# Weight loads paced over batches, and token-major rows in the second experts and the final sum

### Which function is being tuned?

```python
# layer 0: x = x + xattn(x, ctx, 16 heads); x = x + FFN0(norm(x))
#   FFN0: 8 experts, top 1:  y = relu(xf @ W1[e].T + b1[e]) @ W2[e].T + b2[e]
# layer 1: x = xattn pair (causal self attention, then cross attention with ctx)
#   FFN1: 64 experts, top 4 per token, capacity 128 tokens per expert
#   y[t] = sum_k weight[t,k] * (silu(g) * u) @ w2[e_k]
#   a token beyond an expert's capacity gets the output of the expert's
#   last slot (row 127), weighted
out = x + y
```

### What does the change do?

- SyncE, layer 0: the rest of the inputs and the lists are issued at batch 0; row stores come ahead of the zero rows; layer weights are issued at batches 10, 12, 14 and 16, the first experts' weights in five parts at batches 20 to 28.
- SyncE, layer 1: the second experts' weights are issued in three parts at batches 4, 6 and 8 of the pipeline.
- Second experts: all 64 index columns are made by one instruction from the list; the scatter follows the gather by 5 tiles, not 4; `pover` is transposed here, two batches at a time, on PE and DVE.
- Final sum: rows of `c_d` lie token by token (four rows of 512 B together) instead of choice by choice; eight buffers instead of four; ACT does nothing; PE multiplies only.

```diff
@@ setup
-        RC = 4
+        RC = 8
...
-        cb = [vS[:, 0, :], vS[:, 1, :], oT[:, 0, :], oT[:, 1, :]]
+        cb = [big[:, 512 * k:512 * k + 512] for k in range(RC)]
...
@@ sync
             def half_a(at):
-                if at(0) and isinstance(at(0).i, int) and at(0).off < 4:
-
-                    (start_lists, load_rest, load_layer1, load_experts0)[at(0).off]()
-                if at(0):
-                    sp.dma_start(c_rows[at(0).batch], zeros4).then_inc(s_c0, 16)
+                u = at(0)
+                if u and u.batch == 0:
+                    load_rest()
+                    start_lists()
                 if at(-3):
                     store_xn(at(-3), xn0_d)
+                if u:
+                    sp.dma_start(c_rows[u.batch], zeros4).then_inc(s_c0, 16)
+                if u and u.batch in (10, 14):
+                    load_matrices((u.batch - 10) // 4)
+                if u and u.batch in (12, 16):
+                    load_vectors((u.batch - 12) // 4)
+                if u and u.batch in (20, 22, 24, 26, 28):
+                    load_experts0((u.batch - 20) // 2)
...
             sp.wait_ge(s_y, TILES0)
-            sp.dma_start(w1_1, t["w1_1"]).then_inc(s_w1, 16)
-            sp.dma_start(w2_1, t["w2_1"]).then_inc(s_w1, 16)
-
             def half_b(at):
...
                 if t3 and t3.a:
                     store_xn(t3, xn1_d)
+                if t3 and t3.a and t3.batch in (4, 6):
+                    e = slice(0, E1 // 2) if t3.batch == 4 else slice(E1 // 2, E1)
+                    sp.dma_start(w1_1[:, e, :], t["w1_1"][:, e, :]).then_inc(s_w1, 16)
+                if t3 and t3.a and t3.batch == 8:
+                    sp.dma_start(w2_1, t["w2_1"]).then_inc(s_w1, 16)
...
-            sp.dma_start(y127[:, :], y127_d).then_inc(s_y127d, 16)
+            for q in range(2):
+                sp.dma_start(y127[E1 * q:E1 * q + E1, :], y127_d).then_inc(s_y127d, 16)
...
-            c_v4 = c_d.rearrange("(k t) d -> t k d", k=TOPK)
+            c_v4 = c_d.rearrange("(t k) d -> t k d", k=TOPK)
@@ tensor
+            def over_t(u, j):
+                pe.wait_ge(s_hT, u.count(1, -1))
+                if positive(j):
+                    pe.wait_ge(s_poT, j)
+                tr(bank[4][:, P:2 * P], pover[:, 2 * j:2 * j + 2, :].rearrange("p b e -> p (b e)"), ident)\
+                    .then_inc(s_pot, 1)
...
                 if earlier(i, k, 1):
+                    if q == 1:
+                        over_t(u.shift(-1), i * (RING // 2) + k // 2)
                     glu_t(u.shift(-1), 1 - q)
...
             def step_c(i, k):
                 u = Unit(0, i, RC, k)
-                q = k % 2
-                pe.wait_ge(s_po, u.count(1, 1))
-                if positive(n := u.count(1, -1)):
-                    pe.wait_ge(s_poT, n)
-                    pe.nop(nofuse=True)
-                tr(bank[q][0:E1, 0:P], poS[:, k, 0:E1], ident).then_inc(s_pot, 1)
-                pe.wait_ge(s_poT, u.count(1, 1))
+                q, b = k % 2, i * RC + k
                 if positive(n := u.count(1, -1)):
                     pe.wait_ge(s_acc, n)
-                mm(bank[2 + q][:, 0:P], poT[0:E1, k, :], y127[:, :], start=True, stop=True)\
-                    .then_inc(s_ov, 1)
+                rows = slice(E1 * q, E1 * q + E1)
+                mm(bank[2 + q][:, 0:P], pover[rows, b - q:b - q + 2, :].rearrange("p b e -> p (b e)"),
+                   y127[rows, :], start=True, stop=True).then_inc(s_ov, 1)
@@ scalar
-            def step_c(i, k):
-                u = Unit(0, i, RC, k)
...
-                af(poS[:, k, 0:E1], pover[:, bass.ds(i * RC + k, 1), :].rearrange("p o e -> p (o e)"),
-                   ACT.Copy).then_inc(s_po, 1)
-                act.wait_ge(s_pot, u.count(1, 1))
...
-                af(poT[0:E1, k, :], bank[k % 2][0:E1, 0:P], ACT.Copy).then_inc(s_poT, 1)
@@ gpsimd
-            experts(E1, TILES0, 4, xn1_d, c_d, lambda j: ids[:, j % RING:j % RING + 1],
-                    lambda j: idr[:, j % RING:j % RING + 1], indices_there)
+            experts(E1, TILES0, 5, xn1_d, c_d, lambda j: ids1[:, j:j + 1],
+                    lambda j: list1_i[:, j, 0:1], indices_there)
@@ vector
-            def indices(i, k):
...
-                copy(wcol[:, k:k + 1], list1[:, one, 1])
-                v_.tensor_scalar(ids[:, k:k + 1], list1_i[:, one, 0], NTOK - 1, None,
-                                 ALU.bitwise_and).then_inc(s_idx, 1)
+            v_.tensor_scalar(ids1, list1_i[:, :, 0], 2, NTOK - 1, ALU.logical_shift_right,
+                             ALU.bitwise_and).then_inc(s_idx, 1)
...
+            def over_T(j):
+                dve.wait_ge(s_pot, j + 1)
+                copy(pover[:, 2 * j:2 * j + 2, :].rearrange("p b e -> p (b e)"), bank[4][:, P:2 * P])\
+                    .then_inc(s_poT, 1)
...
-                copy(idr[:, k:k + 1], list1_i[:, bass.ds(i * RING + u.r, 1), 0])
-                v_.tensor_scalar(yS[:, k, :], bank[6 + k % 2][:, 0:P], wcol[:, k:k + 1], None,
+                j = i * RING + u.r
+                v_.tensor_scalar(yS[:, k, :], bank[6 + k % 2][:, 0:P], list1[:, j, 1:2], None,
                                  ALU.mult).then_inc(s_y, 1)
...
-                indices(i, k + 4)
+                if k % 2 == 1:
+                    over_T(i * (RING // 2) + k // 2)
```

More of the change, by code:

```diff
@@ L183, in build_program @@
         RING = 8
-        RC = 4
+        RC = 8
         ids = sb("ids", [P, TILES0], I32)
-        idr = sb("idr", [P, RING], I32)
-        wcol = sb("wcol", [P, RING])
         xg = qT[:, :, :].rearrange("p a (b d) -> p (a b) d", d=P)
@@ L208, in build_program @@
         nmT = rdx[:, P:2 * P]
-        list1 = kbd[:, 0, 0:2 * (E1 + 4)].rearrange("p (e c) -> p e c", c=2)
+        list1 = kbd[:, 0, 0:2 * E1].rearrange("p (e c) -> p e c", c=2)
         list1_i = list1.bitcast(I32)
-        y127 = kbd[0:E1, 1, 0:P]
-        cb = [vS[:, 0, :], vS[:, 1, :], oT[:, 0, :], oT[:, 1, :]]
-        poS = pT[:, 0, :].rearrange("p (b d) -> p b d", d=P)
-        poT = pT[:, 1, :].rearrange("p (b d) -> p b d", d=P)
+        ids1 = kbd[:, 2, 0:E1].bitcast(I32)
+        y127 = kbd[:, 1, 0:P]
+        cb = [big[:, 512 * k:512 * k + 512] for k in range(RC)]
         csum2 = prob
-        acc = pTm[:, 0, :].rearrange("p (b d) -> p b d", d=P)
-        acc2 = pTm[:, 1, :].rearrange("p (b d) -> p b d", d=P)
-        outS = kT[:, :].rearrange("p (b d) -> p b d", d=P)
+        acc, acc2, outS = (big[:, 512 * RC + P * RC * k:512 * RC + P * RC * (k + 1)]
+                           .rearrange("p (b d) -> p b d", d=P) for k in range(3))
         core = ctx.enter_context(nc.psum_tensor("core", [P, 4, 512], F32))
@@ L302, in build_program @@
         s_yld = [sem(f"s_yld{k}") for k in range(RING)]
-        s_cld = [sem(f"s_cld{k}") for k in range(RC)]
-        s_po, s_pot, s_poT = sem("s_po"), sem("s_pot"), sem("s_poT")
+        s_cld, CLD = s_ids, 16 * (TILES0 // RING)
+        s_pot, s_poT = sem("s_pot"), sem("s_poT")
         s_ov, s_acc, s_cs, s_fin = sem("s_ov"), sem("s_acc"), sem("s_cs"), sem("s_fin")
-        s_out = [sem(f"s_out{k}") for k in range(RC)]
+        s_out, OUT = s_yld, 16 * (E1 // RING)
         N_LOADS = 2 * 17
@@ L417, in load_rest, with load_matrices, load_vectors @@
                 sp.dma_start(ctx_sb[:, FIRST:NB, :], c_v[:, FIRST:NB, :]).then_inc(s_x[1], 16)
[L419 to L429, removed]
+            def load_matrices(a):
+                for n, dst in (("wq", wq), ("wk", wk), ("wv", wv), ("li1", li1), ("li2", li2),
+                               ("li3", li3), ("b2c", b2c)):
+                    rows = LAT if (a == 1 and n in ("wk", "wv")) else P
+                    sp.dma_start(dst[a][0:rows, :], t[f"{n}{a}"]).then_inc(s_load, 16)
+            def load_vectors(a):
+                for n, dst in (("li1b", li1b), ("li3b", li3b), ("g_ln", g_ln), ("b_ln", b_ln)):
+                    sp.dma_start(dst[a][:, :], t[f"{n}{a}"].partition_broadcast(P)).then_inc(s_load, 16)
+                for k, n in enumerate(("lnxg", "lnxb", "lnyg", "lnyb", "ln3g", "ln3b")):
+                    rows = LAT if (a == 1 and n.startswith("lny")) else P
+                    sp.dma_start(cols[0:rows, a, k:k + 1], t[f"{n}{a}"]).then_inc(s_load, 16)
             def start_lists():
@@ L442, in start_lists, with load_experts0 @@
                 sp.dma_start(xn0_d[NTOK:NTOK + P, :], zeros[:, :]).then_inc(s_init, 16)
[L444 to L449, removed]
+            def load_experts0(k):
+                if k < 4:
+                    e = slice(2 * k, 2 * k + 2)
+                    sp.dma_start(w1T0[:, e, :], t["w1T0"][:, e, :]).then_inc(s_ffnw, 16)
+                    sp.dma_start(w2T0[:, e, :, :], t["w2T0"][:, e, :, :]).then_inc(s_ffnw, 16)
+                else:
+                    sp.dma_start(b1T0, t["b10"]).then_inc(s_ffnw, 16)
+                    sp.dma_start(b2bc0, t["b20"].partition_broadcast(P)).then_inc(s_ffnw, 16)
             c_rows = c_d.rearrange("(n p a) d -> n p a d", p=P, a=4)
```

(67 more changed lines are left out.)

### What does the profiler show before the change?

How to read it: one execution, slowest core, us unless ns; L and a number is a source line. 1 busy time by engine, 2 the same in 40 slices (tenths; PEclk the granted TensorE clock), 3 DMA queues, 4 the chain that set the end, 5 groups by cost and what they waited for, 6 DMA issues and landing times. The chain is left out here.

```text
span 2791.5 us, 96105 instructions
## 1 busy us (share of the span) xinstructions
PE 2456.5 (88%) x35080; PEld 1866.8 (67%) x35080; DVE 2040.9 (73%) x6395; ACT 1624.3 (58%) x3538; POOL 1580.1 (57%) x2644
## 2 busy tenths in 40 slices
PE   6899999968857999999999999999999999956767
PEld 4667676647856777777777777777777777744443
DVE  3677777764434788888888888888888888754445
ACT  3445555524424777777777777777777777641122
POOL 1223232337753566666676666666666666646754
PEclk9999999979978999999999999999999999975555
DMA  9211111112130000000000000000000000001147
GB/s 210 76 40 41 40 37 44 41 24 50 50 121 4 7 8 7 8 8 8 8 6 8 8 8 6 8 8 8 7 7 8 8 8 7 4 5 42 50 118 208
DMA packets 152820, 95.56 MB, mean 34 GB/s; under 512 B 42239, under 2 KB 144273, under 8 KB 151842
## 3 DMA queue, kind: packets, MB, share of 16 engines
q1 hardware_dynamic: 133410, 72.50, 9.4%
q0 software_dynamic: 18944, 16.91, 2.3%
HBM read 51.55 MB, written 39.03 MB: 32 GB/s over the span
## 5 line engine op out<-in xcount | busy, mean ns | idle before, releaser
L1133 POOL TENSOR_SCALAR st_h<-st_h 128x1 f32<-128x1 f32 x192 | 36.6, 191 | 534.8 <-DVE st_h L1330 497.9
L1220 POOL DMA_INDIRECT list_d<-pay,dest x256 | 269.8, 1054 | 118.1 <-issue 102.9
L1631 DVE TENSOR_REDUCE rdx<-core 128x16 f32<-128x1920 f32 (+1 forms) x128 | 284.3, 2221 | 66.2 <-PE core L757 65.9
L1060 ACT ACTIVATE kbd<-core 128x1024 f32<-128x1024 f32 (+1 forms) x256 | 246.0, 1012 | 12.2 <-PE core L795 12.2
L790 PE MATMUL core<-qT,pTm 32*128 32x128 f32 (+1 forms) x4096 | 220.7, 285 | 0.4 <-ACT rdx L1046 0.4
L795 PE MATMUL core<-rdx,cst 32*128 32x128 f32 (+1 forms) x4096 | 207.9, 273 | 0.0
L757 PEld LDWEIGHTS core<-pTm,qT 32*128 32x128 f32 x4096 | 125.8, 186 | 97.7 <-issue 95.2
L790 PEld LDWEIGHTS core<-qT,pTm 32*128 32x128 f32 (+1 forms) x4096 | 162.6, 185 | 19.1 <-issue 10.8
L1077 ACT ACT_TABLE_LOAD x128 | 164.2, 1283 | 2.3
L795 PEld LDWEIGHTS core<-rdx,cst 32*128 32x128 f32 (+1 forms) x4096 | 163.5, 186 | 0.0
L1171 POOL DMA_INDIRECT qT<-xn_d,ids x136 | 131.3, 965 | 54.8 <-issue 37.5
(11 more groups left out here) (239 smaller groups left out, 7384.0 us busy)
## 6 DMA issues: line engine op xcount, KB each, us to landing
c_d<-zeros SPq DMA_DIRECT2D x64, 256.0 KB
xn_d<-xnS SPq DMA_DIRECT2D x128, 64.0 KB
vS<-c_d SPq DMA_DIRECT2D x32, 256.0 KB, 3.5
oT<-c_d SPq DMA_DIRECT2D x32, 256.0 KB, 3.5
big<-in_w SPq DMA_DIRECT2D x1, 4096.0 KB, 12.3
yb<-y_d SPq DMA_DIRECT2D x64, 64.0 KB, 1.8
list_d<-pay,dest POOLq DMA_INDIRECT x256, 2.2
out<-kT SPq DMA_DIRECT2D x64, 64.0 KB, 2.7
```

What stands on the lines that cost most here:

```text
L1060: af(pTb[0:u.T, 2 * k:2 * k + 2, :], core[0:u.T, 2 * k:2 * k + 2, :], ACT.Exp, scale=SCALE).then_inc(s_pexp, 1)
L1220: g_.indirect_dma_start(out=list1_d, out_offset=bass.IndirectOffsetOnAxis(ap=dest[:, v.bs, k:k + 1], axis=0), in_=pay[:, v.bs, k, :], in_o ...
L1631: v_.tensor_reduce(nm[:, :].rearrange("p (g k) -> p g k", g=NG)[:, :, 0:4], core[:, :, 0:4 * T].rearrange("p g (c t) -> p g c t", c=4), AX ...
```

### How fast was the old version?

| what | us |
|---|---|
| time, median of 3 (2793.05 to 2800.57) | 2798.34 |
| profiled execution's own time | 2793.27 |
| span of the profile | 2791.5 |
| PE busy, share of the span | 2456.5, 88% |
| DVE busy | 2040.9, 73% |
| ACT busy | 1624.3, 58% |
| POOL busy | 1580.1, 57% |

### What was predicted before the run?

Four stretches of the end-to-end chain, each bound by something else, add up: 10 + 16 + 3 + 24 = 53 us off 2798.3, about 2745 us; with a little kept back for DMA bursts 2747 us, range 2732 to 2768.

### Did it help?

Run time went down by 2.1%.

The changed kernel takes 2735.62 us, median of 8 runs (2729.96 to 2742.19), beside 2794.8 us for the kernel before (2789.95 to 2800.57). The ratio is 0.9787, 95% interval 0.9772 to 0.9803. The span of the profile is 2733.5 us; before it was 2791.5.

What follows compares the result with a forecast made beforehand.

Steps and rivals of the forecast that it cites:

- Layer 0, forecast 10 us: Start of first layer: pacing the weight loads removes DVE's 8.92 us row-buffer wait, about 10 us with the TensorE restart.
- The slow restart: Start of first layer: slow TensorE restart after DVE's 8.92 us wait, counted within the about 10 us saved.
- Start of layer 1, forecast 16 us: Second layer's start: DVE's 20.69 us idle before the first `yb` row shrinks, 15 to 17 us back, summed as 16.
- Second experts, forecast 3 us: Second experts: 2.59 us scatter distance stays; only start-up waits for the indices go, 3 to 4 us, summed as 3.
- the transposes would be free there: Second experts: 32 extra transposes fit on PE and DVE, which lost as much work and wait for POOL.
- Final sum, forecast 24 us: Final sum: the 1.50 us ACT-PE ping-pong disappears, so 64 batches take 72 us instead of 96, 24 us gained.
- The pieces of 2 KB: Final sum: 2 KB pieces instead of 512 B, named with eight buffers beside SyncE's issues and DMA; no separate size.
- The new pace: Final sum: 1.12 us a batch, above 1.02 us at best from POOL's addition; SyncE's issues and DMA come close.
- The way to a slower kernel: Second experts' tiles go from 2.59 to 3.5 us, final sum stays latency-bound: about 2810 us; slower given 0.02.

### Why was the prediction right?

The main cause of the gain is idle time taken away at three places: 23.7 us in the final sum, 15.5 us before the second layer's first batch and 11.4 us in layer 0, out of 58 us between the two profiled spans (2791.5 and 2733.5 us). The forecast was 2747 us (2732 to 2768), 51 us off 2798.3; measured were 2735.6 us, 59.2 us off the 2794.8 us that the kernel before took over eight runs. The forecast's parts, 10 + 16 + 3 + 24, are close to the measured ones, 11.4, 15.5, 5.2 and 23.7. The last 2.2 us lie in the first experts, which no part of the forecast covers; the same code took from 198.2 to 200.4 us there in seven traces (201.1 us before), so they may be variation.

- **Layer 0, forecast 10 us, measured 11.4 us.** The reason was right: the store of a row tile came late behind weights and DVE waited 8.92 us to overwrite its buffer. Part of the lateness was SyncE's own issuing: it reached the first row store 13 us after the row was there. The slow restart that the forecast added shows too: the granted TensorE clock was 0.50 from 75 to 85 us before, and is 1.00 there now. With the weights alone put back in front, and row stores still ahead of the zero rows, an 8.21 us wait came back and the end of layer 0 moved from about 590 to 601.2 us.
- **Start of layer 1, forecast 16 us, measured 15.5 us.** DVE idled 20.69 us for a 64 KB row tile behind 6 MB of weights, and 5.27 us now. With the weights put back in front it idled 20.53 us. Layer 1 itself did not grow (1677.8 us from first `yb` addition to last routing scatter, before and after), so the weights moved into it cost nothing. By the traces the two starts together are worth 26.9 us (11.4 + 15.5). With both placements put back the profiled execution was 24.5 us longer but the median only 15.9 us (against a kernel on the same chip that differs from the changed one by pieces of 512 B alone), so their worth in median time may be less. That a small load behind a large one waits for it agrees with the Trainium skill, "DMA: Bandwidth & Descriptors", section "Queues, rings and completion order": each DMA engine takes the descriptors of a ring in order. The trace shows the wait, not the ring.
- **Second experts, forecast 3 us, measured 5.2 us, for another reason.** The forecast took it from start-up waits for the indices. Start-up did not change: first gather to first scatter took 9.7 us before and 9.6 us after. The difference is 4.9 us from first to last scatter (162.7 and 157.8 us). One wait for indices did go, 1.40 us before the fifth gather, but the first scatter still had to wait for its first result. With a lag of five tiles one more gather is out before the first scatter, so one pair less, 2.6 us, follows at GpSimd's pace; and one stall late in the kernel before, 2.0 us beyond the usual gap of 0.30, has no fellow after (its row is below). This split is read from one trace of each kernel; the lag was not tried alone, and the stall may be chance. That the transposes would be free there was right: without them the stage took 158.0 us. The reason given, that PE and DVE had lost as much work, holds for DVE alone; PE lost none in this stage and had time because it waits for gathered rows, its weight loads for 30.1 us in all.

```profile
2666.82 1.01 POOL L1179 DMA_INDIRECT c_d<-vS,idr  x1 [2.31 <-PE core L697]
```

- **Final sum, forecast 24 us, measured 23.7 us.** Here the size was right and the step behind it incomplete. The forecast named the round of ACT copy, PE transpose, ACT copy and matmul, exactly 1.50 us a batch, as the bound, and the transfers only as something that comes close to the new pace. There were two bounds of nearly equal height. With that round out but four buffers and 512 B pieces as before, the final sum took 101.3 us, only 2.6 us less than before (103.9 us). With eight buffers and 2 KB pieces but the round put back it took 102.7 us. Only round out and buffers at eight together give 80.2 us. The second bound is the round trip of a buffer: its transfer (3.5 us from issue to landing before), GpSimd's addition, DVE's, the store and the next issue, spread over four buffers, 1.45 us a batch with four buffers alone. In the trace before it stood beside the first as 47.1 us of GpSimd waiting for these rows, and the forecast passed over it. The size came out right since the change doubled the buffers as well.
- **The pieces of 2 KB**, counted as a help in the forecast, gave nothing: with 512 B pieces and eight buffers the pace was 1.12 us, against 1.13 us.
- **The new pace**, guessed at 1.12 us above a floor of 1.02 us (GpSimd's addition of 0.72 us and a gap of 0.30), is 1.13 us. That the guess was so close is luck: it allowed for SyncE's issues and the transfers, and neither sets the pace. What the floor missed is that the additions lengthen each other when they overlap. GpSimd's lasts 0.84 instead of 0.72 us, DVE's last one 0.66 instead of 0.29 us, and with a gap of 0.29 us that makes 0.84 + 0.29 = 1.13 us on GpSimd, while DVE has no idle time left. Whether DVE holds GpSimd back beyond its usual gap is not shown.
- **The way to a slower kernel** (transposes lengthening the second experts' tiles to 3.5 us) did not come: the tiles stay at 2.59 us. Its 2810 us does not follow from its own terms either: 2798.3 + 58 us for longer tiles, less 26 us for the two starts, is 2830 us if the final sum gives nothing, and 2806 us only if it gives its 24 us.

### What carries over to other kernels?

When one wait repeats with an exact period, look still for a second loop of about the same length: a resource that others wait 47 us for in a 100 us stage is a bound of its own, hidden behind the first, and removing one of two equal bounds gives nearly nothing. Large weight loads belong after the first small loads and stores that a pipeline needs to start, also where everything shares one in-order issuer; 6 MB in front of 64 KB cost 15.5 us in the trace, and the same bytes spread over a few batches of the running pipeline cost nothing. Buffers in flight, not the size of the pieces, set the pace of a load-add-store loop here.

### What did the runs show of the hardware?

- DVE's and GpSimd's additions on SBUF operands slow each other, and the one that starts second is lengthened. In the changed kernel's final sum DVE's middle addition starts just before GpSimd's and keeps its 0.28 us, while GpSimd's then takes 0.84 instead of 0.72 us. DVE's last addition starts while GpSimd's runs and takes 0.66 instead of 0.29 us; this was so in 60 of the 62 batches in which it started there. The Trainium skill, "GPSIMD Engine Reference", section "1. Specifications", says that the SBUF interfaces are shared with VectorE, with contention when a DVE instruction has two SBUF inputs; the trace agrees: DVE's last addition, which has two, ends right after GpSimd's (2702.25 and 2702.10 us). DVE's addition with one operand in PSUM keeps its 0.28 us even where it lies wholly within GpSimd's, as here in the kernel before:

```profile
2755.23 0.83 POOL L1306 TENSOR_TENSOR prob<-vS 128x256 f32<-128x256 f32 x1 [0.67 <-DMA vS<-c_d]
...
2755.39 0.28 DVE L1762 TENSOR_TENSOR pTm<-xres,core 128x128 f32<-128x128 f32 x1
```

- With 512 B pieces the DMA engines moved 289 GB/s while busy all of the time, from 2650 to 2710 us of that kernel's final sum; with 2 KB pieces 298 GB/s at a share of 0.97 in the same window of the changed kernel:

```profile
2650.00:2710.00 60.00, 42.08 (x107) 26.49 (x108) 55.33 (x160) 0.00 (x0) 44.43 (x54) 0.50 1.00 289
```

```profile
2650.00:2710.00 60.00, 41.86 (x106) 26.36 (x106) 55.69 (x160) 0.00 (x0) 44.19 (x53) 0.50 0.97 298
```

The columns are the window, its length, busy us (and instructions) of PE, PEld, DVE, ACT and POOL, the granted clock, the DMA share and GB/s. The granted TensorE clock was 0.50 in both, its lower level of 1.2 GHz, with PE busy 42 of 60 us. So a busy share of 1.00 did not yet mean lost time: both ran at the pace that GpSimd and DVE set. In the kernel before, with four buffers, the same reads of 512 B moved 217 GB/s.
